# Softmax gate weights by a tanh on ScalarE, and the normalization shifts on VectorE

**Trace summary.** One profiled execution on the slowest core, in us unless ns is written; L12 is line 12 of the kernel. 1 busy time (PEld: TensorE's weight loads), 2 busy tenths in 40 slices (PEclk: granted clock), 3 DMA queues, 4 the chain that ended last, 5 costly groups with the idle time before them and its releaser, 6 DMA issues.

```text
span 880.5 us, 12251 instructions
## 1 busy us (share of the span) xinstructions
PE 595.9 (68%) x3221; PEld 519.2 (59%) x3221; DVE 462.0 (52%) x1838; ACT 235.4 (27%) x576; POOL 475.9 (54%) x504
## 2 busy tenths in 40 slices
PE   3772577758969779999898978684843842838500
PEld 3762466647857667888787867574642741736500
DVE  4756786655546775566657745252432420524522
ACT  3420323014223423334343323141211310312200
POOL 5413577356675555777776545747373076063174
PEclk9995577658767977889788889797995985878855
DMA  7295011144454436667666567575664642647421
GB/s 152 71 294 140 14 28 33 53 160 134 141 150 139 153 102 212 186 191 230 195 185 199 165 215 227 148 213 153 191 181 139 204 143 78 181 154 213 133 77 60
DMA packets 85130, 132.93 MB, mean 151 GB/s; under 512 B 14818, under 2 KB 58330, under 8 KB 85062
## 3 DMA queue, kind: packets, MB, share of 16 engines
q1 hardware_dynamic: 73062, 109.39, 41.6%
q0 software_dynamic: 11520, 22.35, 8.5%
q10 hardware_dynamic: 480, 0.41, 0.4%
HBM read 92.01 MB, written 43.75 MB: 154 GB/s over the span
## 4 chain that ended last, share of the span: by engine, by line
PE 33%; another core or an unknown queue 10%; issue 9%; DVE 5%; POOL 3%; ACT 3%; DMA 2%; SPq 2%; DVEq 1%; POOLq 0%; ACTq 0%
PE gu L619 18%; PE dn L619 7%; POOL gat L1065 3%; PE mx L619 3%; PE xTp L791 3%; PE tr L619 2%; DMA space<-xbuf 1%; ACT x L929 1%; DVE space L1491 1%; ACT space L941 1%; ACT space L947 1%; DVE space L1500 1%; ACT z L918 1%; DVE rec L1448 1%
## 5 line engine op out<-in xcount | busy, mean ns | idle before, releaser
L1491 DVE SCALAR_TENSOR_TENSOR space<-gu,wts,space 128x256 f32<-128x256 f32 x228 | 108.7, 480 | 301.3 <-ACT space L947 123.8
L619 PE MATMUL gu<-space,wts 128*128 128x256 f32 x912 | 263.2, 433 | 0.0
L1065 POOL DMA_INDIRECT gat<-ybuf,ypos x180 | 177.0, 983 | 144.9 <-issue 78.3
L1051 POOL DMA_INDIRECT xbuf<-x,pos x180 | 187.3, 1040 | 106.3 <-issue 55.4
L947 ACT ACTIVATE space<-gu,wts 128x256 f32<-128x256 f32 x228 | 107.4, 473 | 425.8 <-PE gu L619 242.3
L619 PEld LDWEIGHTS gu<-space,wts 128*128 128x128 f32 x912 | 186.9, 219 | 24.5 <-issue 1.1
L619 PEld LDWEIGHTS dn<-wts,space 128*128 128x128 f32 x912 | 131.2, 211 | 48.9 <-DVE space L1491 21.4
L619 PE MATMUL dn<-wts,space 128*128 128x128 f32 x912 | 135.7, 297 | 31.0 <-issue 16.6
L791 PE MATMUL xTp<-cst,space 128*128 128x128 f32 x228 | 51.0, 310 | 97.4 <-ACT space L941 50.3
L791 PEld LDWEIGHTS xTp<-cst,space 128*128 128x128 f32 x228 | 29.7, 158 | 107.5 <-issue 90.8
L993 POOL TENSOR_TENSOR rs<-ve,nhalf 128x4 f32<-128x4 f32 (+2 forms) x39 | 40.6, 1041 | 33.9 <-DVE ve L1288 32.9
(11 more groups left out here) (190 smaller groups left out, 686.3 us busy)
## 6 DMA issues: line engine op xcount, KB each, us to landing
wts<-wall SPq DMA_DIRECT2D x114, 450.0 KB
space<-xbuf SPq DMA_DIRECT2D x114, 128.0 KB
ybuf<-space SPq DMA_DIRECT2D x114, 128.0 KB
xt<-in_txt_dram SPq DMA_DIRECT2D x16, 256.0 KB
xbuf<-zero_rows SPq DMA_DIRECT2D x4, 1024.0 KB, 11.4
xbuf<-zero_rows SPq DMA_DIRECT2D x32, 128.0 KB
out_dram<-gat SPq DMA_DIRECT2D x16, 256.0 KB
xbuf<-x,pos POOLq DMA_INDIRECT x180
```

Source lines behind the costliest of these rows:

```text
L619: return nc.tensor.matmul(o, l, r, start=a, stop=z_)
L1051: nc.gpsimd.indirect_dma_start(out=xbuf, out_offset=bass.IndirectOffsetOnAxis(pos[0:p, c:c + 1], 0), in_=x2[n % NX2][0:p, m // 2 * D:(m // ...
L1065: nc.gpsimd.indirect_dma_start(out=gat[b][0:p, (k * W4 + j) * D:(k * W4 + j + 1) * D], out_offset=None, in_=ybuf[g], in_offset=bass.Indire ...
L1491: V.scalar_tensor_tensor(hid[q % 4], gu_ps[q % 3][:, SLOT:2 * SLOT], wts[k % NW][:, W_B + HT + t:W_B + HT + t + 1], sil[q % 3], ALU.add, A ...
```

**Timings so far.**

- time, median of 3 runs: 879.39 us (868.61 to 880.86)
- the profiled execution: 882.34 us, its span 880.5 us
- mean granted TensorE clock in it: 0.79 of full speed
- busy PE, PEld (weight loads): 595.9 us (68%), 519.2 us (59%)
- busy DVE, ACT, POOL: 462.0 us (52%), 235.4 us (27%), 475.9 us (54%)
- the chain that ended last, by engine: PE 33%, unknown queue 10%, issue 9%, DVE 5%, POOL 3%, ACT 3%, DMA 2%

**Reference program.**

```python
h = tok(x)                        # image patches: shifts, norm, 8x8 conv to 128 channels: 169 tokens
h = concatenate([h, txt], 1)      # (16, 169 + 512, 128), f32
h = h + attn(layernorm(h))        # decayed cumulative sum over tokens, then @ mix_w.T + mix_b
h = h + ffn(layernorm(h))

def layernorm(x, eps=1e-5):
    return (x - mean(x)) / sqrt(var(x) + eps)

def ffn(x):                       # 8 experts, top 2
    logits = x @ Wg
    topw, topi = top_k(logits, 2)
    topw = softmax(topw)          # the gate weights of the change
    g, u = split(x @ Wgu[e] + bgu[e], 2)
    eo = (silu(g) * u) @ Wd[e] + bd[e]
    return sum over the two experts of topw * eo
```

**Patch.** The two softmax weights of the top two logits are taken as `0.5 -+ 0.5 tanh(gap / 2)`: a Tanh activation on ScalarE and two operations on VectorE, where there were a power on GpSimd and an addition, a reciprocal and a product on VectorE. The shift `-mean * rstd` of both layer normalizations is one fused operation on VectorE, placed some slots behind the power, where there were a negation on VectorE and a product on GpSimd. The image part's own first normalization (`image_scale`) stays as it is. The diff leaves out only the declarations of buffers and semaphores.

```diff
--- before.py
+++ after.py
@@ -134,12 +134,12 @@
 SLOTS = 16
 FIRST = -4
 ITERS = 30
-AT = dict(text_load=(5, 8), text_stats=(4, 3), text_var=(4, 4), norm1=(4, 8), z_norm=(4, 14),
+AT = dict(text_load=(5, 8), text_stats=(4, 3), text_var=(4, 4), norm1=(4, 8), text_shift=(4, 12), z_norm=(4, 14),
           z_T=(3, 11), text_decay=(3, 12), text_sums=(3, 13), text_y=(3, 14),
-          mix=(2, 5), mixed=(2, 6), mixed_stats=(2, 7), mixed_var=(2, 8), norm2=(2, 11), x_norm=(2, 14),
+          mix=(2, 5), mixed=(2, 6), mixed_stats=(2, 7), mixed_var=(2, 8), norm2=(2, 11), mixed_shift=(2, 13), x_norm=(2, 14),
           x_T=(1, 2), x_keep=(1, 3), logits=(1, 6), keep_logits=(1, 9), top_value=(1, 11), top_index=(1, 14),
-          gate_exp=(1, 15), routing=(1, 15), rank=(0, 3), place=(0, 4), weights=(0, 5))
-TEXT_STEPS = ("text_load", "text_stats", "text_var", "norm1", "z_norm", "z_T", "text_decay", "text_sums", "text_y")
+          gate_tanh=(0, 2), routing=(1, 15), rank=(0, 3), place=(0, 4), weights=(0, 5))
+TEXT_STEPS = ("text_load", "text_stats", "text_var", "norm1", "text_shift", "z_norm", "z_T", "text_decay", "text_sums", "text_y")
 SCATTER_SLOTS = (5, 6, 7, 8, 10, 11, 13, 14)
 TABLE_SLOT, PAD_SLOT, RESULT_SLOT = 5, 7, 11
 
@@ -388,8 +386,7 @@
         top8 = sb("top8", [P, W4 * E])
         idx8 = sb("idx8", [P, W4 * E], U32)
         gap = sb("gap", [P, W4])
-        ex = sb("ex", [P, W4])
-        ex1 = sb("ex1", [P, W4])
+        th = sb("th", [P, W4])
 
         gu_ps = [bank("gu0"), bank("gu1"), bank("gu2")]
         xT_ps = bank("xTp")
@@ -947,6 +944,13 @@
                 nc.scalar.activation(sil[q % 3], gu_ps[q % 3][:, 0:SLOT], ACT.Silu,
                                      bias=wts[k % NW][:, W_B + t:W_B + t + 1]).then_inc(W.sil_ok, 1)
 
+            def gate_tanh(n):
+                p, w = parts(n), width(n)
+                act.wait_ge(W.gap_ok, n + 1)
+                wait(act, W.w0_ok, n)
+                wait(act, W.w1_ok, n)
+                nc.scalar.activation(th[0:p, 0:w], gap[0:p, 0:w], ACT.Tanh, scale=0.5).then_inc(W.th_ok, 1)
+
             for i in range(FIRST, ITERS):
                 for s in range(SLOTS):
                     for _ in second("norm", i, s):
@@ -959,6 +963,8 @@
                         silu(k, t)
                         if t == 0 and not last_of_group(k):
                             tile_keep(k + 1)
+                    if due("gate_tanh", i, s):
+                        gate_tanh(chunk_of("gate_tanh", i))
                     if due("x_keep", i, s):
                         x_keep(chunk_of("x_keep", i))
                     if due("x_norm", i, s):
@@ -1022,23 +1028,11 @@
                 b = item(n)
                 wait(pool, W.z_ok, b)
                 rstd(rs1, ve1, W4, W.ve1_ok, W.rs1_ok, b + 1, P)
-                pool.wait_ge(W.nm1_ok, b + 1)
-                pool.wait_ge(W.rs1_ok, b + 1)
-                tt(sh1[:, :], nm1[:, :], rs1[:, :], ALU.mult).then_inc(W.sh1_ok, 1)
 
             def norm2(n):
                 p, w = parts(n), width(n)
                 wait(pool, W.x2_ok, n)
                 rstd(rs2, ve2, w, W.ve2_ok, W.rs2_ok, n + 1, p)
-                pool.wait_ge(W.nm2_ok, n + 1)
-                pool.wait_ge(W.rs2_ok, n + 1)
-                tt(sh2[0:p, 0:w], nm2[0:p, 0:w], rs2[0:p, 0:w], ALU.mult).then_inc(W.sh2_ok, 1)
-
-            def gate_exp(n):
-                p, w = parts(n), width(n)
-                pool.wait_ge(W.gap_ok, n + 1)
-                wait(pool, W.w1_ok, n)
-                tt(ex[0:p, 0:w], euler[0:p, 0:w], gap[0:p, 0:w], ALU.pow).then_inc(W.ex_ok, 1)
 
             def scatter(n, m):
                 p, w = parts(n), width(n)
@@ -1079,8 +1073,6 @@
                         norm1(chunk_of("norm1", i))
                     if due("norm2", i, s):
                         norm2(chunk_of("norm2", i))
-                    if due("gate_exp", i, s):
-                        gate_exp(chunk_of("gate_exp", i))
                     if s in SCATTER_SLOTS and 0 <= i < CHUNKS:
                         scatter(i, SCATTER_SLOTS.index(s))
                     for n, j, k in gathers(i, s):
@@ -1279,15 +1271,20 @@
                 p, w = parts(n), width(n)
                 dve.wait_ge(W.rec2_ok, n + 1)
                 wait(dve, W.ve2_ok, n)
-                wait(dve, W.nm2_ok, n)
+                wait(dve, W.sh2_ok, n)
                 for j in range(w):
                     last = V.bn_aggr(mv2[0:p, 2 * j:2 * j + 2], rec2[0:p, 6 * j:6 * j + 6])
                 last.then_inc(W.mv2_ok, 1)
                 dve.wait_ge(W.mv2_ok, n + 1)
                 wait(dve, W.rs2_ok, n)
                 V.tensor_scalar(ve2[0:p, 0:w], mv2[0:p, 1:2 * w:2], 1e-5, None, ALU.add).then_inc(W.ve2_ok, 1)
-                wait(dve, W.sh2_ok, n)
-                V.tensor_scalar(nm2[0:p, 0:w], mv2[0:p, 0:2 * w:2], -1.0, None, ALU.mult).then_inc(W.nm2_ok, 1)
+
+            def mixed_shift(n):
+                p, w = parts(n), width(n)
+                dve.wait_ge(W.rs2_ok, n + 1)
+                wait(dve, W.x2_ok, n)
+                V.scalar_tensor_tensor(sh2[0:p, 0:w], mv2[0:p, 0:2 * w:2], -1.0, rs2[0:p, 0:w], ALU.mult, ALU.mult
+                                       ).then_inc(W.sh2_ok, 1)
 
             def keep_logits(n):
                 p, w = parts(n), width(n)
@@ -1310,7 +1307,7 @@
                 for j in range(w):
                     last = V.max_index(idx8[0:p, j * E:(j + 1) * E], top8[0:p, j * E:(j + 1) * E], lg[0:p, j * E:(j + 1) * E])
                 last.then_inc(W.idx_ok, 1)
-                wait(dve, W.ex_ok, n)
+                wait(dve, W.th_ok, n)
                 V.tensor_tensor(gap[0:p, 0:w], top8[0:p, 1:w * E:E], top8[0:p, 0:w * E:E], ALU.subtract).then_inc(W.gap_ok, 1)
 
             def routing(n):
@@ -1345,14 +1342,10 @@
 
             def weights(n):
                 p, w = parts(n), width(n)
-                dve.wait_ge(W.ex_ok, n + 1)
-                wait(dve, W.w0_ok, n)
+                dve.wait_ge(W.th_ok, n + 1)
                 w0, w1 = [w2[0:p, (n * 2 + k) * W4:(n * 2 + k) * W4 + w] for k in range(2)]
-                V.tensor_scalar(ex1[0:p, 0:w], ex[0:p, 0:w], 1.0, None, ALU.add).then_inc(W.ex1_ok, 1)
-                dve.wait_ge(W.ex1_ok, n + 1)
-                V.reciprocal(w0, ex1[0:p, 0:w]).then_inc(W.w0_ok, 1)
-                dve.wait_ge(W.w0_ok, n + 1)
-                V.tensor_tensor(w1, ex[0:p, 0:w], w0, ALU.mult).then_inc(W.w1_ok, 1)
+                V.tensor_scalar(w0, th[0:p, 0:w], -0.5, 0.5, ALU.mult, ALU.add).then_inc(W.w0_ok, 1)
+                V.tensor_scalar(w1, th[0:p, 0:w], 0.5, 0.5, ALU.mult, ALU.add).then_inc(W.w1_ok, 1)
 
             def place(n):
 
@@ -1452,15 +1445,19 @@
                 b = item(n)
                 dve.wait_ge(W.rec1_ok, b + 1)
                 wait(dve, W.ve1_ok, b)
-                wait(dve, W.nm1_ok, b)
+                wait(dve, W.sh1_ok, b)
                 for j in range(W4):
                     last = V.bn_aggr(mv1[:, 2 * j:2 * j + 2], rec1[:, 6 * j:6 * j + 6])
                 last.then_inc(W.mv1_ok, 1)
                 dve.wait_ge(W.mv1_ok, b + 1)
                 wait(dve, W.rs1_ok, b)
                 V.tensor_scalar(ve1[:, :], mv1[:, 1:2 * W4:2], 1e-5, None, ALU.add).then_inc(W.ve1_ok, 1)
-                wait(dve, W.sh1_ok, b)
-                V.tensor_scalar(nm1[:, :], mv1[:, 0:2 * W4:2], -1.0, None, ALU.mult).then_inc(W.nm1_ok, 1)
+
+            def text_shift(n):
+                b = item(n)
+                dve.wait_ge(W.rs1_ok, b + 1)
+                wait(dve, W.z_ok, b)
+                V.scalar_tensor_tensor(sh1[:, :], mv1[:, 0:2 * W4:2], -1.0, rs1[:, :], ALU.mult, ALU.mult).then_inc(W.sh1_ok, 1)
 
             def text_decay(n):
                 b = item(n)
@@ -1563,6 +1560,10 @@
                         mixed_stats(chunk_of("mixed_stats", i))
                     if due("mixed_var", i, s):
                         mixed_var(chunk_of("mixed_var", i))
+                    if due("text_shift", i, s):
+                        text_shift(chunk_of("text_shift", i))
+                    if due("mixed_shift", i, s):
+                        mixed_shift(chunk_of("mixed_shift", i))
                     if due("keep_logits", i, s):
                         keep_logits(chunk_of("keep_logits", i))
                     if due("top_value", i, s):
```

More of the change, by code:

```diff
@@ L380, in program @@
         ve2 = sb("ve2", [P, W4])
-        nm1 = sb("nm1", [P, W4])
-        nm2 = sb("nm2", [P, W4])
         rs1 = sb("rs1", [P, W4])
@@ L412, in program @@
                      "im_conv im_h im_rec im_mv im_ve im_neg im_rs im_sh im_z im_zT im_zs im_cum im_carry im_y "
-                     "rec1_ok mv1_ok ve1_ok nm1_ok rs1_ok sh1_ok z_ok zT_ok zs_ok cum_ok y_ok "
-                     "mix_ok h1_ok rec2_ok mv2_ok ve2_ok nm2_ok rs2_ok sh2_ok x2_ok xT_ok x2T_ok lg_ok "
-                     "kept_ok top_ok idx_ok gap_ok ex_ok ex1_ok w0_ok w1_ok hit_ok mask_ok more_ok seen_ok "
```

(3 more changed lines are left out.)

**Estimate beforehand.** The prediction took expert tiles, with PE at 33% of the last-ending chain, to bound the kernel, and the change to act beside them. A few us gained on GpSimd and a few lost on VectorE gave minus 2 us: 877 us, range 864 to 891.

**Effect.** The edit cost 4.2% of the run time.

The kernel with the change takes 912.92 us (median of 10 runs, 905.56 to 920.89) against 876.57 us before (10 runs, 868.61 to 880.86): 1.0416 times, 95% interval 1.0369 to 1.0463. It is slower by 36 us. The profiled execution after has a span of 914.2 us at a mean granted clock of 0.781.

A forecast was written before the change was run, and what follows sets the result against it.

The forecast's parts named there:

- no engine had new work of any size: All engines: POOL loses 31.8 of 475.9 us busy, DVE nearly even, ACT gains 23 tiny activations, about 5 us.
- a Tanh needs no table load of its own: ScalarE: one 1.3 us table load served Silu, Identity and Copy; Tanh was expected to need none.
- The fear of 46 loads, 59 us: ScalarE: if Tanh is not in Silu's table, two loads per chunk, about half delaying silu, giving some 908 us.
- ScalarE would go on waiting for the shifts of the second normalization about as long: ScalarE: nearly all of its 57.3 us in six waits for shifts stays, as variance and power remain ahead.
- what it no longer computes it will mostly wait: GpSimd: little of the 31.8 us of work removed was on the path, so it mostly becomes idle time.
- The 36.0 us that it idled ahead of the powers: GpSimd before the change: 11 waits for the gap ahead of the gate power, read as sign of little work on the path.
- A few us lost: VectorE: a few us lost where it now waits behind GpSimd's queue of 1 us gathers.
- minus 2 us in all: Whole kernel: a few us gained on GpSimd before group ends, a few lost in VectorE's waits, net minus 2 us.
- slower by over 2%: Whole kernel: outcome given chance 0.10, against 0.84 for within 2% and 0.06 for faster by over 2%.

**Why the prediction was wrong.**

The main cause of the 36 us is a wait that went with the work. The gate power on GpSimd had to wait for the gap (the difference of the top two logits), behind a chunk's scatters and ahead of the next gathers, and so held the gathers back. With the power gone, scatters and gathers follow each other in single runs of 13, 13 and 25 indirect DMAs for chunks 19 to 21, where there had been 7, 7 and 19 and then, after a pause, six gathers. In such runs TensorE's semaphores move late, up to 11.4 us behind its matmul records in the longest one, and TensorE is busy 56% of the time, where it is 80% outside them. With one line added to the changed kernel, GpSimd waiting for the gap at that place and computing nothing, it took 887.94 us instead of 912.92 us, 25 us less by the medians. The kernel before, with its power kept but moved behind the gathers, took 900.68 us instead of 876.06 us, 25 us more, without a Tanh and with the same work on every engine. That the missing pause costs most of the 36 us is shown by these two runs; how the runs of DMAs delay the others is not.

Point by point:

- That no engine had new work of any size was right: 23 Tanhs took 4.7 us, VectorE did 4 us less, GpSimd 33 us less.
- That a Tanh needs no table load of its own was right: the run after shows one load of 1283 ns, as before. The fear of 46 loads, 59 us, was the strongest way to slower that the prediction named, and it didn't come about; its 908 us lay near the measured 912.92 us by chance, as the slowness had another cause. The Trainium skill (ScalarE: Activation LUTs, "Table sets: the hidden batching unit") says that tables are loaded by sets of functions and that functions of one set share a load; the trace agrees, with one load of 1283 ns for Silu, Tanh, Identity and Copy.
- That ScalarE would go on waiting for the shifts of the second normalization about as long was right: 58.8 us after, 57.3 us before.
- The step that failed: "what it no longer computes it will mostly wait". GpSimd did idle more, but in another place, and the prediction put the change of place at nothing. The 36.0 us that it idled ahead of the powers were read as idle time that costs nothing and gives nothing; they kept the gathers apart from the scatters. Freed of them, GpSimd issued the six gathers first, 7 to 8 us of them, and waited then: 157.5 us for the positions, where it had been 50.6 us. Three chunks with such a tail lie in the stretch from the positions of chunk 19 to those of chunk 22, which took 154 us instead of 132 us with the whole change, 150 us with the Tanh alone, and 148 us with the power moved behind the gathers.
- "A few us lost" by the shift behind GpSimd's queue, within the sum of "minus 2 us in all",, named a wait that is there but small, 3.8 us of VectorE for the power. It left out a larger one: the shift stands behind the products of the tiles in VectorE's own queue. With the shifts moved alone it came 5.7 us after the variance, where it had come 2.0 us after it (mean of chunks 12 to 19). That kernel took 880.31 us against 873.25 us, a ratio of 1.0135 with an interval of 1.0014 to 1.0257, so the cost is some 7 us, and not well known.
- What is left of the 36 us when the wait is put back, 12 us by the medians (887.94 us against 876.06 us), isn't shown to be the shifts: with the Tanh alone and the same wait, and both shifts where they had been, the kernel took 890.37 us, 14 us over the same 876.06 us. Part of it may be that a bare wait is no pause where the gap has come already, while the power took 1.04 us each time; this stays open.
- The forecast ended at 891 us, 22 us short, and gave slower by over 2% a chance of 0.10. It had no term for an instruction whose wait orders the DMAs behind it.

**What to carry to other kernels.**

Before an instruction is taken off an engine that also issues DMAs, ask what its wait orders: which transfers stand behind it, and when they will go without it. Idle time in front of a small instruction can be the pacing of a stream, and if the work moves the wait can stay: one wait without work was worth 25 us here. And a small result moved into the queue of a busy engine should be priced by its place there, not by its length.

**What the runs showed of the hardware.**

Where GpSimd issues indirect DMAs back to back, 1.0 us each and 0.3 us apart, TensorE's semaphores move late by the trace, although the DMA share falls (from 0.64 before to 0.56 after, between the positions of chunks 19 and 22). The trace holds the times at which semaphores moved. In the kernel after the change GpSimd issues 25 such DMAs in a row from 618 to 650 us, and these are TensorE's groups at its start, in program order, with the end by the matmul records and the time when its semaphore moved (paired by order, read from the trace's semaphore events):

```
group                      ended     semaphore moved   late by
logits                     621.60    625.21             3.6
gate-up, second half       622.57    627.35             4.8
down                       623.46    631.64             8.2
transpose of the tile      623.68    633.76            10.1
gate-up of the next tile   624.55    635.91            11.4
```

The semaphores moved at intervals of 2.1 or 4.3 us while the matmuls had long ended; after the last gather of the run (ended at 650.1 us) five moves of TensorE's semaphores came within 0.26 us, at 653.55 to 653.81 us, while a single gate-up matmul takes 0.44 us and each move stands for a group of several. So by these events TensorE had worked, and the news of it was late. Why it is late is not shown by any run here; some records and events are missing from the traces (this one has 200 moves for the 228 groups of gate-up matmuls), the ends of matmuls are modelled by the profiler, and the pairing rests on the order. Nor do such runs explain every "remote" wait: with the whole change and the wait put back, 105 of 136 us lie in or up to 3 us behind runs of eight and more.

The Trainium skill (Perfetto Trace Analysis, "DMA Instruction — SWDGE (GPSIMD)") says that the profiled end of such an instruction is the end of descriptor generation and not of the data's movement. So the 1.0 us records above would be GpSimd at work on descriptors; the traces here show only that the stalls come while these records follow each other.

Short runs are not free of it. With the whole change and the wait put back, GpSimd issued six gathers in a row from 633.7 to 641.2 us; a group of gate-up matmuls had ended at 637.19 us, its semaphore moved at 642.19 us, and ScalarE stood:

```profile
642.21 0.47 ACT L944 ACTIVATE space<-gu,wts 128x256 f32<-128x256 f32 x1 [6.48 <-remote]
```

From 340 us on, in the kernel before, the next move of TensorE's semaphore came over 1 us late for 76% of its groups that ended within runs of eight and more indirect DMAs, for 54% within runs of four to seven, and for 6% where no such DMA was being issued; after, the shares are 77, 56 and 4%. (A move that is missing from the trace makes a group look later than it was.) So any such DMAs go with late semaphores, and in the one long run followed above the lateness grew from 3.6 to 11.4 us. That a pause lets it run down would fit, but is an inference from these events.
